# Moving one scalar unit from VectorE to GpSimd and one vector component to TensorE in the node stage of a graph network layer

### What is the reference?

```python
h = jnp.maximum(_layernorm(x, axis=-1), 0.0)
xj = h[dst]; s = xj[:, :64]; v = xj[:, 64:].reshape(e, 32, 3)
# messages m0 (e x 64) and m1 (e x 32 x 3) from s, v and edge attributes
agg = jax.ops.segment_sum(msg, src, num_segments=n)
a0 = agg[:, :64]; a1 = agg[:, 64:].reshape(n, 32, 3)
xs = h[:, :64];   xv = h[:, 64:].reshape(n, 32, 3)
u0 = einsum('nu,nv,uvw->nw', xs, a0, Wu_ss) * INV64 + einsum('nui,nvi,uvw->nw', xv, a1, Wu_vv) * (INV_SQRT3 * INV32)
u1 = einsum('nu,nvi,uvw->nwi', xs, a1, Wu_sv) * INV_SQRT2048 + einsum('nui,nv,uvw->nwi', xv, a0, Wu_vs) * INV_SQRT2048
u0 = u0 + xs @ Lu_s * INV8
u1 = u1 + einsum('nui,uw->nwi', xv, Lu_v) * INV_SQRT32
out = x + h + concatenate([u0, u1.reshape(n, 96)])
```

### What was edited?

`SS_SIZES` loses the scalar units of the fourth round, so a tile has 19 chunks on VectorE and not 20; GpSimd makes them as a thirteenth product, which comes first in the tile and takes `s_b` as its factor. `TWO_PARTS` gains `k` = 1: GpSimd adds two components there and TensorE contracts the third in a block of its own. The buffers of `G` come from a table: three in turn for the first twelve products, a fourth for the thirteenth. The sources of rounds 1, 2 and 3 are issued inside the accumulation of the last `svs` chunk of the round before: for rounds 1 and 2 after the three matmuls of the second side and ahead of the rider, for round 3 between the two sides. The positions of the blocks follow the new chunk numbers.

```diff
--- before.py
+++ after.py
@@ -32,7 +32,7 @@
 KW = V // 4
 
 
-SS_SIZES = (2, 2, 2, 2)
+SS_SIZES = (2, 2, 2, 0)
 SS_DVE = sum(SS_SIZES)
 KS_G = SS_DVE // JS
 JG = 2
@@ -682,7 +682,7 @@
     NP = 3
     P = [sb(f"P{r}", [128, 2 * C3, T]) for r in range(NP)]
     VP = [sb(f"VP{r}", [128, C3, JV, T]) for r in range(2)]
-    NB = 3
+    NB = 4
     G = [sb(f"G{r}", [128, JG, T]) for r in range(NB)]
     u0 = sb("u0", [128, T])
     u1 = sb("u1", [128, T])
@@ -776,13 +776,15 @@
     chunks_g = [(i // JS, order_j[(i - first_j) % JS]) for i in range(SS_DVE, JS * KS, JG)]
     NG = len(chunks_g)
 
-
-    order_g = ["g", "g", "v", "g", "g", "g", "x", "v", "g", "g", "g", "v", "g", "g", "g", "v", "g"]
-
-    G_AFTER = [1, 2, 5, 6, 7, 9, 10, 12, 13, 14, 16, 18]
-    V_AFTER = [3, 8, 13, 19]
-    TWO_PARTS = [2, 3]
-    W_AFTER = {2: 11, 3: 18}
+    buf_g = [g % 3 for g in range(NG - 1)] + [NB - 1]
+
+
+    order_g = ["g", "g", "v", "g", "g", "g", "x", "v", "g", "g", "g", "v", "g", "g", "g", "v", "g", "g"]
+
+    G_AFTER = [1, 2, 5, 6, 7, 9, 10, 11, 13, 14, 15, 17, 18]
+    V_AFTER = [3, 8, 13, 18]
+    TWO_PARTS = [1, 2, 3]
+    W_AFTER = {1: 6, 2: 12, 3: 17}
 
 
 
@@ -810,7 +812,7 @@
         return max(m for m, (k, j0) in enumerate(chunks_g) if k == n)
 
     TURN = 7
-    DOUBLE = {13: [0], 14: [1, 2], 18: [3], 19: [4]}
+    DOUBLE = {13: [0], 14: [1, 2], 17: [3], 18: [4]}
     TAKE_SUMS = 10
     FINISH, LIN = 5, 1
 
@@ -908,20 +910,25 @@
 
     @block.gpsimd
     def _(pool):
-        last_use = [max([m for m in range(g) if m % NB == g % NB], default=None) for g in range(NG)]
-        last_use = [max(m for m in range(NG) if m % NB == g % NB) - NG if m is None else m
+        last_use = [max([m for m in range(g) if buf_g[m] == buf_g[g]], default=None) for g in range(NG)]
+        last_use = [max(m for m in range(NG) if buf_g[m] == buf_g[g]) - NG if m is None else m
                     for g, m in enumerate(last_use)]
 
         def products(t, u, g):
             k, j0 = chunks_g[g]
-            pool.wait_ge(s_more_in[k - 1], t * 32 + 32)
+            if k == 0:
+                pool.wait_ge(s_in[u], (t - u) * 16 + 32)
+                by = s_b[u][:, :]
+            else:
+                pool.wait_ge(s_more_in[k - 1], t * 32 + 32)
+                by = s_more[:, k - 1, :]
             if g == 0:
                 pool.wait_ge(h_ready, (t + 1) * COPIES)
-            if not (is0(t) and g < NB):
+            if not (is0(t) and last_use[g] < 0):
                 pool.wait_ge(taken_g, t * NG + last_use[g] + 1)
             nc.gpsimd.tensor_tensor(
-                G[g % NB][:, :, :], s_a[u][:, j0:j0 + JG, :],
-                s_more[:, k - 1, :].unsqueeze(1).broadcast_to((128, JG, T)), ALU.mult).then_inc(made_g, 1)
+                G[buf_g[g]][:, :, :], s_a[u][:, j0:j0 + JG, :],
+                by.unsqueeze(1).broadcast_to((128, JG, T)), ALU.mult).then_inc(made_g, 1)
 
         def add_components(t, k):
             vp = VP[k % 2]
@@ -1125,7 +1132,7 @@
         stops = {g: max(n for n, st in enumerate(plan) if g in groups(st[0])) for g in range(2 + C3)}
         starts = {g: min(n for n, st in enumerate(plan) if g in groups(st[0])) for g in range(2 + C3)}
 
-        def accumulate(t, at, u, p):
+        def accumulate(t, at, u, p, next_sources=None, early=False):
             kind, k, c = plan[at]
 
             def add(g, w, moving, begin, end):
@@ -1154,8 +1161,14 @@
                 for side in range(2):
                     for c in range(C3):
                         ins = add(2 + c, sum_w[:, k, :], p[:, C3 * side + c, :], side == 0, side == 1)
+                        if next_sources and side == 1 and c == C3 - 1:
+                            ins.then_inc(taken, 1)
+                    if next_sources and side == 1 and not early:
+                        next_sources()
                     if (at_chunk[at], side) in rides:
                         ride(t, u, (at_chunk[at], side))
+                    if next_sources and side == 0 and early:
+                        next_sources()
             return ins
 
 
@@ -1175,7 +1188,7 @@
             j, half = piece // 2, piece % 2
             if what == "g":
                 k, j0 = chunks_g[m]
-                w, moving = w_ss[:, (j0 + j) * KS + k, :], G[m % NB][:, j, :]
+                w, moving = w_ss[:, (j0 + j) * KS + k, :], G[buf_g[m]][:, j, :]
             else:
                 w, moving = w_vv[:, j * KV + m, :], VP[m % 2][:, 0 if what == "v" else 2, j, :]
             to = (U0 if half else U1)[C3 * V:C3 * V + V, 0:T]
@@ -1206,21 +1219,23 @@
                 back(t - 1)
             at = 0
             for n in range(NCH):
-                if n in vv_first[1:]:
-                    sources(t, u, vv_first.index(n), last)
                 if n == vv_first[LIN]:
                     pe.sem_inc(passed_pe, 1)
                     accumulate(t, at, u, None)
                     at += 1
                 if chunks[n][0] != "vv":
                     pe.wait_ge(made, t * NCH + n + 1)
-                    ins = accumulate(t, at, u, P[p_before[n] % NP])
-                    ins.then_inc(taken, 1)
+                    p = P[p_before[n] % NP]
+                    if n in odd_at[:-1]:
+                        i = odd_at.index(n) + 1
+                        accumulate(t, at, u, p, lambda: sources(t, u, i, last), not SS_SIZES[i])
+                    else:
+                        accumulate(t, at, u, p).then_inc(taken, 1)
                     at += 1
                 for what, m in after.get(n, []):
                     if what == "g":
                         pe.wait_ge(made_g, t * NG + m + 1)
-                        ins = accumulate(t, at, u, G[m % NB]).then_inc(taken_g, 1)
+                        ins = accumulate(t, at, u, G[buf_g[m]]).then_inc(taken_g, 1)
                     elif what == "w":
                         pe.wait_ge(made, t * NCH + vv_at[m] + 1)
                         accumulate(t, at, u, VP[m % 2][:, 2, :, :])
```

### Where does the old version spend its time?

The page is one execution under the profiler, slowest core; times in us unless marked ns, Lnnn a source line. Parts: engine busy times, 40 slices in busy tenths (PEclk is TensorE's granted clock), DMA queues, the critical chain, the costliest instruction groups (busy, mean ns, idle before and its releaser), DMA issues.

```text
span 6035.0 us, 125184 instructions
## 1 busy us (share of the span) xinstructions
PE 5622.8 (93%) x41800; PEld 2892.2 (48%) x41800; DVE 5546.0 (92%) x8328; ACT 2639.6 (44%) x4401; POOL 5547.1 (92%) x2729
## 2 busy tenths in 40 slices
PE   4999999999779999999999999999999999999998
PEld 4998898888723333333333333333333333333333
DVE  4877787878679999999999999999999999999998
ACT  3655555555433434343434344444434343434343
POOL 4888888888779999999999999999999999999998
PEclk7999999999989999999999999999999999999999
DMA  8666666666578787878787878787778777777775
GB/s 284 138 122 121 123 125 119 124 124 121 95 165 174 158 173 158 173 158 173 159 172 161 171 161 171 160 171 161 170 161 170 163 170 163 168 165 167 165 166 108
DMA packets 512855, 943.14 MB, mean 156 GB/s; under 512 B 234704, under 2 KB 397888, under 8 KB 494972
## 3 DMA queue, kind: packets, MB, share of 16 engines
q1 hardware_dynamic: 296300, 811.97, 59.5%
q0 software_dynamic: 216400, 129.70, 13.9%
HBM read 745.55 MB, written 226.52 MB: 161 GB/s over the span
## 4 chain that ended last, share of the span: by engine, by line
PE 32%; DVE 26%; issue 12%; ACT 1%; DMA 0%; DVEq 0%; POOL 0%; SPq 0%; ACTq 0%; POOLq 0%
DVE VP L1076 15%; PE U L1150 13%; DVE P L1076 11%; PE ring L1107 6%; PE U L1133 6%; PE U L1182 3%; PE U L1139 2%; ACT ring L998 1%; PE ring L1091 1%; PE ring L1093 1%; DMA v_more<-sum_vectors 0%; DVEq L1054 0%; DVEq L1067 0%; DMA A<-agg 0%; POOL G L922 0%
## 5 line engine op out<-in xcount | busy, mean ns | idle before, releaser
L922 POOL TENSOR_TENSOR G<-s_a,s_more 128x1000 f32<-128x1000 f32 x1200 | 2775.5, 2346 | 31.1 <-DMA s_more<-sum_scalars 31.1
L1076 DVE TENSOR_TENSOR P<-ring,v_ba 128x3000 f32<-128x3000 f32 x800 | 2586.6, 3276 | 18.3 <-PE ring L1107 17.3
L1133 PE MATMUL U<-P,sum_w 128*32 128x500 f32 x9600 | 1454.7, 584 | 122.6 <-DVE P L1076 122.6
L1182 PE MATMUL U<-VP,w_vv 128*32 128x500 f32 x3200 | 1445.9, 584 | 0.3 <-POOL VP L937 0.3
L1076 DVE TENSOR_TENSOR VP<-ring,v_ba 128x2000 f32<-128x2000 f32 (+1 forms) x800 | 1335.8, 1712 | 54.9 <-ACT ring L998 54.9
L1150 PE MATMUL U<-G,w_ss 128*32 128x500 f32 x9600 | 1249.8, 588 | 6.2
L998 ACT ACTIVATE ring<-v_more 128x1000 f32<-128x1000 f32 x600 | 477.8, 796 | 1306.7 <-DVE P L1076 1253.0
L359 POOL DMA_INDIRECT agg<-total,to_i x400 | 812.1, 2030 | 187.8 <-issue 129.3
L1133 PEld LDWEIGHTS U<-P,sum_w 128*32 128x32 f32 x9600 | 364.9, 109 | 927.1 <-issue 489.7
L1107 PE MATMUL ring<-s_a,w_u 64*128 64x500 f32 x1600 | 778.0, 606 | 33.5 <-DVE VP L1076 20.6
L643 PE MATMUL acc<-msg,same 125*125 125x164 f32 x3200 | 782.2, 398 | 1.0 <-ACT total L565 0.9
(11 more groups left out here) (80 smaller groups left out, 7432.3 us busy)
## 6 DMA issues: line engine op xcount, KB each, us to landing
v_more<-sum_vectors SPq DMA_DIRECT2D x400, 562.5 KB, 11.5
s_a<-h_scalars SPq DMA_DIRECT2D x100, 1000.0 KB, 10.9
v_ba<-h_vectors SPq DMA_DIRECT2D x200, 375.0 KB, 6.1
v_ba<-sum_vectors SPq DMA_DIRECT2D x400, 187.5 KB, 5.3
s_more<-sum_scalars SPq DMA_DIRECT2D x600, 125.0 KB, 6.9
sum_vectors<-st SPq DMA_DIRECT2D x600, 62.5 KB, 1.7
agg<-zeros POOLq DMA_DIRECT2D x25, 1262.5 KB, 36.7
xn<-x SPq DMA_DIRECT2D x100, 312.5 KB
```

The costliest lines, as they stand in the source:

```text
L922: nc.gpsimd.tensor_tensor(G[g % NB][:, :, :], s_a[u][:, j0:j0 + JG, :], s_more[:, k - 1, :].unsqueeze(1).broadcast_to((128, JG, T)), ALU.m ...
L1076: nc.vector.tensor_tensor(out, banks(n).unsqueeze(2).broadcast_to((128, end - first, repeats, T)), b, ALU.mult).then_inc(made, 1)
L1133: return nc.tensor.matmul(to, w, moving, start=(at == starts[g] and begin), stop=(at == stops[g] and end))
L1182: ins = nc.tensor.matmul(to, w[:, V * half:V * half + V], moving, start=(n == first_ride and not half), stop=(n == last_ride))
```

### How long did it take before?

| | |
|---|---|
| median of 3 runs | 6041.4 us (6037.54 to 6043.1) |
| profiled execution, its own time | 6036.96 us |
| its span | 6035.0 us |
| PE busy | 5622.8 us, 93% |
| VectorE (DVE) busy | 5546.0 us, 92% |
| GpSimd (POOL) busy | 5547.1 us, 92% |
| ScalarE (ACT) busy | 2639.6 us, 44% |
| chain that ended last | PE 32%, DVE 26%, issue 12%, ACT 1% |
| mean granted clock of TensorE | 0.978 of full speed |

### What was predicted before the run?

VectorE sets the 43.2 us tile, with GpSimd the next floor. Of 1.1 us released, GpSimd's floor and PE's extra work take about 0.7; 0.38 x 100 = 38 us saved gives 6003 us, range 5955 to 6050.

### Did it help?

Run time went up by 1.6%.

The changed kernel takes 6132.55 us (median of 3, 6130.65 to 6139.2) against 6041.4 us. The recorded ratio is 1.0156, 95% interval 1.0142 to 1.0169; the two medians by themselves divide to 1.0151. The kernel is slower by 91 us, 0.9 us for each of the 100 tiles. The profiled execution has a span of 6128.8 us.

The account below looks back on a forecast made before the run.

Parts of the forecast that it names:

- the two displaced riders of a tile: Node stage, two of four source steps: the fourth narrow matmul runs partly alone, costing 0.2 us net of up to 1.7.
- strongest way to the other side: Node stage: both displaced matmuls cost 0.84 us and PE waits in the last round; 43.5 us a tile, about 6070; slower 0.14.
- the lag as handed on: PE's source steps: a lagging fourth matmul is handed on to the next block, 1.22 us where 1.02 is usual.
- PE waiting between the two halves in the last round: Last round of a tile: PE stands between two halves of a product until VectorE delivers; part of the 43.5 us case.
- VectorE's release: Node stage: VectorE loses one two-unit product a tile, about 1.1 us by start times, and could run at 41.9 us.
- GpSimd's exchange: Node stage: GpSimd gains a 2.35 us product, loses a 2.34 us addition, stays near 42.2 to 42.4 us, becoming the floor.
- PE's extra block: Node stage: one more four-matmul block for the third component, 0.84 us, taking PE from 41.8 to about 42.6 us a tile.

### Why was the prediction wrong?

**The outcome.** Forecast were 6003 us, a gain of 38, with a range of 5955 to 6050; measured were 6132.55 us, a loss of 91.

**The main cause** is the place of the sources ahead of the fourth narrow matmul. TensorE contracts each side of a six-plane product with three matmuls of 32 columns, and a fourth one of another product, the rider, fills the fourth strip at the same time. With the sources (the matmuls that make VectorE's next operand, and that take the full width of the array) between them, the rider runs afterwards and costs PE a block of time of its own, twice a tile. With that order alone undone, the changed kernel took 5985.25 us in place of 6132.55, 147 us or 1.47 us a tile less; with the sources of two rounds put ahead of the rider in the kernel before, by which they also came earlier, it took 6155.26 us in place of 6035.11. In the profile after, the lone rider starts at 3033.20 us and the next instruction at 3034.15.

**The step that failed** is the term for the two displaced riders of a tile, which the prediction put at 0.2 us a tile net, "of up to 1.7". PE's busy time shows 43.8 us a tile with the order of the change and 42.1 with it undone, 1.7 us; 1.47 us of that reached the kernel's time. The prediction had the facts: its strongest way to the other side was both riders at their full 0.84 us, together with a wait in the last round, which it put at 43.5 us a tile and 6070 us. That figure was itself too low by the prediction's own terms: 42.6 us of PE work and 1.68 us for two riders make 44.3 us a tile before any wait. The changed kernel's tile takes 44.2 us. What made the small number wrong was the thought that a rider issued late runs beside the block behind it. It does, as 3001.64 us in the profile after shows, but a strip that has one matmul more than the others stays one behind until an instruction over the full width has to wait for it; the work of the longest strip counts. The trace of the kernel before already had a small case of this. There a fourth strip that lagged by 0.22 us made the full-width sources start 1.16 us after the block on `G` of 3013.77 us, where 0.95 us is usual:

```profile
3014.93 0.68 PE L1107 MATMUL ring<-s_a,w_u 64*128 64x500 f32 x1
...
3024.64 1.02 PE L1150 MATMUL U<-G,w_ss 128*32 128x500 f32 x8
3025.59 0.68 PE L1107 MATMUL ring<-s_a,w_u 64*128 64x500 f32 x1
```

The prediction read the lag as handed on, and not as paid for in full at the next full-width matmul.

The Trainium skill, "TensorE: Matmul & The Clock Gate", section "The mechanism", puts the span of a pack of narrow matmuls at the duration of one matmul plus about 4 ns for each further tile, and says that matmuls start and end in program order. By that rule a lone tile lasts as long as a full pack, and the trace agrees: 0.93 to 0.95 us from a lone rider to what follows it, and 0.95 us from a block of four to the full-width sources (3024.64 to 3025.59); between two blocks of four it is 0.84 us.

**PE waiting between the two halves in the last round** was the other half of that unfavourable way. It did not happen: in the changed kernel the sources of round 3 start at 3010.14 us, with no idle time recorded, right behind the last rider. With the riders put back beside their matmuls PE is early enough to wait there, 18.2 us in 79.6 tiles, 0.23 us a tile.

**VectorE's release, 1.1 us a tile,** was there as work, though smaller: its busy time went from 3385/78.7 = 43.0 to 3249/77.0 = 42.2 us a tile, 0.8 us, and its waits grew by more than that, to 1.64 us for PE and 0.32 us for ScalarE. The prediction let it flow through apart from the riders, GpSimd and PE, and gave the earlier sources no worth. They have a large one, 136 us: with the riders beside their matmuls the changed kernel takes 5985.25 us with early sources and 6121.5 us with the sources at the top of their rounds. With the sources left at the top of their rounds, the moved unit and component made the kernel slower than the kernel before, 6121.5 us in place of 6035.11, by a loop of waits between two engines that were both only 95.5% busy: VectorE 1.98 us a tile for the sources, PE 1.98 us for VectorE's products. In round 3, the last, VectorE has 1.19 us less to do between the product that releases the sources and the one that needs them; it waits 0.68 us there, against nothing before. The largest wait, 0.93 us after 0.17 before, is in round 2, behind the round with PE's extra block. With that block left out of the changed kernel the wait of round 2 fell from 0.62 to 0.20 us, which points to PE's added work as its cause. How the 86 us divide between the two was not measured.

**GpSimd's exchange** of an addition for a product, put at no change in its work, was right: its busy time is 3248/77.0 = 42.2 us a tile, before and after. It is a floor that the changed kernel does not touch; with the riders beside their matmuls GpSimd is 98.7% busy and waits for hardly anybody but VectorE, and the tile is 42.7 us, where the prediction had 42.8. That this agrees is in part luck: the 42.7 us depend on the early sources, 136 us in 100 tiles, for which the prediction had no term.

**PE's extra block** (the one for the third component) was sized at 0.84 us; taking it out of the changed kernel (and that part of the result with it) saved 0.85 us a tile, 6047.86 us in place of 6132.55. With the riders put back, though, PE's busy time rose only from 41.8 to 42.1 us. Busy time of pipelined matmuls covers short gaps (a matmul is shown as 0.58 us and the next starts 0.42 us after it), so part of the 41.8 us was hidden waiting. The kernel before shows one such gap:

```profile
3002.30 0.60 PE L1133 MATMUL U<-P,sum_w 128*32 128x500 f32 x3
...
3003.04 0.68 PE L1107 MATMUL ring<-s_a,w_u 64*128 64x500 f32 x1
```

These starts are 0.74 us apart and no idle time is shown, though VectorE's product that releases the sources ends only at 3002.99 us, and with the riders put back the same step takes 0.54 us (3029.24 to 3029.78). How much of the 41.8 us such gaps make up in all was not worked out.

**The sum by parts,** in the order in which the runs undo them: moved work and new places of the blocks, with the sources at the top of their rounds, 6121.5 - 6035.1 = +86 us; early sources with the riders beside their matmuls -136 us; riders behind the sources +147 us. The three make +97 us, the measured difference being 91 to 97 by which median of the kernel before is taken. The parts depend on each other, so another order would give other shares.

### What carries over to other kernels?

When narrow matmuls share the array, count PE's time by the longest column strip between two full-width instructions, and put nothing of full width between the members of a pack; here a late member cost as much as a whole pack. When work leaves the busiest of three nearly equal engines, look for the operand that it then needs sooner: here the release was had only when its producer's fixed order gave it earlier. And when a change has several parts, the best version may lack one of them: here the order of rider and sources turns a loss of 1.6% into a gain of 0.8%.

### What did the runs show of the hardware?

A strip that lags is not evened out by the blocks behind it. In the changed kernel the fourth strip carried its lag from 3001.64 to 3009.21 us, across blocks on `G`, `P` and `VP`, and paid for it in front of the next sources. And two engines can each lose time to the other while neither is full: with the sources back at the top of their rounds, PE and VectorE each waited 1.98 us a tile for the other and were both 95.5% busy; with the sources early in the kernel before, they waited 1.15 and 1.22 us and were both 97.1% busy.
